# One core, four sequences: the load order at the start and the place of the turned scores are changed

**Trace summary.** How to read it: one execution, slowest core, us unless ns; L and a number is a source line. 1 busy time by engine, 2 the same in 40 slices (tenths; PEclk the granted TensorE clock), 3 DMA queues, 4 the chain that set the end, 5 groups by cost and what they waited for, 6 DMA issues and landing times.

```text
span 639.5 us, 12646 instructions
## 1 busy us (share of the span) xinstructions
PE 489.0 (76%) x4745; PEld 299.4 (47%) x4745; DVE 450.4 (70%) x1395; ACT 265.6 (42%) x450; POOL 171.9 (27%) x277
## 2 busy tenths in 40 slices
PE   0688989899988888878888778786867815746787
PEld 0547766556534344444456435453443503323455
DVE  1444436767877757675529369978999899999933
ACT  0123232264676667655774744342522103313321
POOL 0100033113532223332222532252424112222120
PEclk9958888699999899998989959667867657568689
DMA  8250014303443444241340551044121300000000
GB/s 338 59 166 1 1 35 106 58 3 100 106 102 95 101 101 100 75 108 42 79 101 3 149 131 24 2 108 91 53 51 34 75 1 2 2 0 2 1 9 17
DMA packets 42105, 42.12 MB, mean 66 GB/s; under 512 B 3747, under 2 KB 38970, under 8 KB 39614
## 3 DMA queue, kind: packets, MB, share of 16 engines
q1 hardware_dynamic: 41326, 36.66, 24.2%
q10 hardware_dynamic: 720, 4.66, 1.8%
HBM read 24.68 MB, written 16.26 MB: 64 GB/s over the span
## 4 chain that ended last, share of the span: by engine, by line
PE 44%; DVE 38%; ACT 7%; DMA 4%; issue 4%; POOL 1%; SPq 1%; POOLq 0%; ACTq 0%; DVEq 0%
PE single L785 7%; DVE rowmax L1212 7%; DVE s L1247 6%; DVE m L1240 5%; DVE s L1265 5%; PE single L569 5%; DVE m L1260 5%; PE pair L669 4%; ACT PT L991 4%; PE pair L868 3%; PE pair L681 3%; PE pair L851 2%; PE pair L724 2%; PE pair L738 2%; DMA row_vectors<-in_rows 2%
## 5 line engine op out<-in xcount | busy, mean ns | idle before, releaser
L991 ACT ACTIVATE PT<-pair 128x1024 f32<-128x1024 f32 x136 | 137.1, 1024 | 85.9 <-PE pair L840 66.4
L1212 DVE TENSOR_REDUCE rowmax<-pair 128x4 f32<-128x1024 f32 x96 | 113.1, 1219 | 34.5 <-PE pair L724 34.1
L785 PE MATMUL single<-PT,V 128*9 128x256 f32 x1024 | 75.3, 414 | 7.4 <-ACT PT L991 6.1
L1372 POOL TENSOR_SCALAR mask<-s 128x1024 bf16<-128x1024 f32 x32 | 33.5, 1048 | 115.1 <-DVE s L1265 96.5
L1316 POOL TENSOR_TENSOR rstd<-ve,minus_half 128x2 f32<-128x2 f32 x36 | 25.6, 712 | 104.5 <-DVE ve L1073 103.7
L1240 DVE MAX8 m<-pair 128x8 f32<-128x256 f32 x128 | 45.3, 416 | 10.8 <-PE pair L820 10.5
L559 PE MATMUL single<-ident,natural 128*128 128x128 f32 x112 | 25.7, 314 | 35.4 <-DVE natural L1083 30.8
L1247 DVE MATCH_REPLACE8 s<-m,pair 128x256 f32<-128x256 f32 x128 | 51.5, 414 | 0.0
L1265 DVE MATCH_REPLACE8 s<-m,s 128x256 f32<-128x256 f32 x128 | 50.9, 408 | 0.0
L1260 DVE MAX8 m<-s 128x8 f32<-128x256 f32 x128 | 44.7, 410 | 0.0
L903 ACT CAST negmax<-single 16x256 bf16<-16x256 f32 (+1 forms) x48 | 17.1, 356 | 60.5 <-PE single L770 60.5
(11 more groups left out here) (161 smaller groups left out, 932.7 us busy)
## 6 DMA issues: line engine op xcount, KB each, us to landing
arena<-parts_scratch SPq DMA_DIRECT2D x40, 384.0 KB, 5.3
parts_scratch<-arena SPq DMA_DIRECT2D x40, 192.0 KB, 2.3
parts_scratch<-arena SPq DMA_DIRECT2D x40, 128.0 KB, 1.9
parts_scratch<-arena SPq DMA_DIRECT2D x40, 64.0 KB, 1.7
weights<-in_mats ACTq DMA_DIRECT2D x1, 1664.0 KB, 7.5
weights<-in_mats ACTq DMA_DIRECT2D x1, 1412.5 KB, 10.5
weights<-in_mats SPq DMA_DIRECT2D x1, 1280.0 KB, 6.3
gates<-gates_scratch SPq DMA_DIRECT2D x4, 320.0 KB, 7.3
```

What stands on the lines that cost most here:

```text
L785: mm = pe.matmul(single(out_key)[VQ * c:VQ * c + VC, 0:T], V[s][:, k * H + h, :], PT[e][:, c % 2, k, :], start=(k == 0), stop=(k == NT - 1 ...
L991: nc.scalar.activation(PT[e][:, :, :, :].rearrange("p a b t -> p a (b t)"), pair(key)[:, :, :], ACT.Exp, scale=SCALE).then_inc(pair_done(k ...
L1212: nc.vector.tensor_reduce(maxima_of(s, a, j // n)[:, :, :, j % n].rearrange("q t p -> q p t"), pair(key)[:, :, :].rearrange("q p (t k) -> ...
```

**Timings so far.**

| what | value |
|---|---|
| median of three runs | 640.38 us (632.48 to 648.41) |
| the profiled execution's own time | 641.39 us |
| its span, first to last instruction | 639.5 us |
| mean granted TensorE clock | 0.84 |
| TensorE busy | 489.0 us (76%) |
| VectorE busy | 450.4 us (70%) |
| ScalarE busy | 265.6 us (42%) |
| GpSimd busy | 171.9 us (27%) |

**Reference program.**

```python
# L0: softmax attention to the context, then three routed experts and a gate
q = layer_norm(x) @ Wq;  k = ctx @ Wk;  v = ctx @ Wv
evidence = softmax(q @ k.T * 128**-0.5) @ v
combined = concat([nx, evidence, anchor])
routed = sum_e softmax(combined @ router_W + router_b)[e] * expert_e(combined)
x = x + sigmoid(gate(combined)) * (routed @ out_w + out_b)
# L1, L2 self, L2 cross: 16 heads of width 8, full softmax over 256 keys
x = x + softmax(q @ k.T / sqrt(8)) @ v @ Wp + bp        # L1; L2 twice in this manner
x = x + gelu(h @ mlp_w1 + b1) @ mlp_w2 * gate_mlp       # L2
# L3: windows of 64 keys; then the 16 best of 256 keys; then SwiGLU
x = x + windowed_attention(h) * g_msa
top_s, top_i = top_k(q @ k.T / sqrt(8), 16);  x = x + softmax(top_s) @ v[top_i] @ w_co * g_mca
x = x + (silu(a) * b) @ w_m2 * g_mlp
```

**Patch.** At the start, SyncE issues the identity and the context of sequence 0 right behind its `x`, and the conditions and row vectors after that. ScalarE issues the small matrices, then `cols`, and issues the two big groups (`mod` 1664 KB, `l0` 1412.5 KB) only once `x` and the context of sequence 0 have landed. VectorE's preparations become three steps (`conds`, `idents`, `rows`) that stand in its order behind `apply` of sequence 0's first norm, and TensorE's first instruction no longer waits for the cast identity.

In the three full attentions, `scores_T` of head pairs 0, 1 and 2 stand behind `scores` of head pairs 5, 6 and 7. The first `values` step stands right behind the turning of the second group of maxima. All order strings and buffer assignments are new; of them only one line is shown.

```diff
@@ -120,15 +120,18 @@
                 steps.append(("scores", a, j))
                 if j == HP // 2 - 1:
                     steps += [("max_parts", a, 0), ("maxT", a, 0)]
-            steps += [("max_parts", a, 1), ("maxT", a, 1)]
-            for j in range(HP):
+                if j >= HP // 2 + 1:
+                    steps.append(("scores_T", a, j - HP // 2 - 1))
+                if j == HP - 1:
+                    steps += [("max_parts", a, 1), ("maxT", a, 1), ("values", a, 0)]
+            for j in range(HP // 2 - 1, HP):
                 steps.append(("scores_T", a, j))
-                if j >= 2 and j % 2 == 0:
+                if j % 2 == 0:
                     steps.append(("values", a, j // 2 - 1))
             steps.append(("values", a, HP // 2 - 1))
         return steps + [("out_natural", a), ("out_turn", a), ("project", a)]
 
-    steps = norm(LN_L0) + [("l0_qkv",)] + [("products",)] * (s == 0)
+    steps = norm(LN_L0) + [("conds",), ("idents",), ("rows",)] * (s == 0) + [("l0_qkv",)] + [("products",)] * (s == 0)
     steps += [("l0_scores",), ("l0_v",), ("stats", LN_KV), ("l0_normalise",), ("apply", LN_KV), ("l0_probs_turn",), ("l0_evidence",),
               ("l0_router",), ("l0_router_norm",), ("l0_hidden", 0), ("l0_hidden", 1), ("turn", LN_KV),
               ("l0_experts",), ("l0_gate",), ("l0_routed_turn",), ("l0_out",), ("ones_rows",)]
@@ -147,7 +150,7 @@
             "window_values", "top", "top_T", "out_natural", "out_turn", "project", "gelu", "mlp2", "swiglu", "swiglu_up", "mlp3"}
 ACT_STEPS = {"turn", "l0_qkv", "l0_scores", "l0_probs_turn", "l0_evidence", "l0_router", "l0_hidden", "l0_routed_turn", "l0_v",
              "l0_gate", "qkv", "v", "maxT", "scores_T", "windows_T", "top_T", "values", "window_values", "out_turn", "gelu", "swiglu"}
-DVE_STEPS = {"stats", "apply", "products", "l0_scores", "l0_normalise", "l0_router", "l0_router_norm", "l0_hidden", "l0_experts",
+DVE_STEPS = {"conds", "idents", "rows", "stats", "apply", "products", "l0_scores", "l0_normalise", "l0_router", "l0_router_norm", "l0_hidden", "l0_experts",
              "l0_out", "scores", "windows", "top", "rest", "out_natural", "project", "mlp2", "swiglu", "swiglu_up", "mlp3"}
 POOL_STEPS = {"stats", "project", "mlp2", "mlp3", "max_parts", "qkv", "split1", "split2", "ones_rows", "rest"}
 SP_STEPS = {"qkv", "split1", "split2", "stack_read", "maxT", "store"}
 ORDERS = {
     "pe":
-        "00121000201010001012100101012231020011312212110030300000203201032003000120011200031011212021310110313010222032"
...
+        "01010001101010000110010102101010123221212100020200032002303001220110132030211100031211011202311103011011331012"
...
 }
@@ -359,8 +363,8 @@
         cols_loaded, ident_loaded, rows_loaded, conds_loaded = (sem(f"{n}_loaded") for n in ("cols", "ident", "rows", "conds"))
         group_loaded = {g: sem(f"{g}_loaded") for g in MATS}
         tanh_all_done, silu_all_step, mods_step = sem("tanh_all_done"), sem("silu_all_step"), sem("mods_step")
-        gates_written, const_set, psum_zeroed, split_step, rows_spread, pool_const = (
-            sem(n) for n in ("gates_written", "const_set", "psum_zeroed", "split_step", "rows_spread", "pool_const"))
+        gates_written, const_set, ident_cast, psum_zeroed, split_step, rows_spread, pool_const = (
+            sem(n) for n in ("gates_written", "const_set", "ident_cast", "psum_zeroed", "split_step", "rows_spread", "pool_const"))
 
         PER_SEQ = ("x_loaded", "c_loaded", "gates_loaded", "stored", "norm_step", "rstd_done", "xn_done", "l0_step", "router_exp",
                    "tanh0_done", "x_updated", "part_done", "left_done", "scratch_written", "stacked", "ones_set", "max_step",
@@ -368,7 +372,6 @@
         S = {n: [sem(f"{n}{s}") for s in range(B)] for n in PER_SEQ}
 
         CONSTS = 2
-        IDENTS = 1
         MODS_STEPS = 5
         POOL_CONSTS = 1 + B
 
@@ -506,11 +509,10 @@
                 sp.dma_start(cx[s], ins["ctx"][s].rearrange("(t p) c -> p t c", p=128)).then_inc(S["c_loaded"][s], 16)
 
             load_x(0)
+            sp.dma_start(ident[:, :], ins["ident"]).then_inc(ident_loaded, 16)
+            load_context(0)
             sp.dma_start(cond_all[:, :], ins["cond_all"]).then_inc(conds_loaded, 16)
-            sp.dma_start(ident[:, :], ins["ident"]).then_inc(ident_loaded, 16)
-            sp.dma_start(cols[:, :], ins["cols"]).then_inc(cols_loaded, 16)
             sp.dma_start(rowf[0][:, :], ins["rows"]).then_inc(rows_loaded, 16)
-            load_context(0)
             for s in range(1, B):
                 load_x(s)
                 load_context(s)
@@ -764,6 +766,8 @@
 
             def max_turn(s, a, g):
                 key = (s, "maxT", a, g)
+                if a == A_L1:
+                    pe.wait_ge(ident_cast, 1)
                 pe.wait_ge(S["max_step"][s], max_parts_done(a, g))
                 single_is_free(key)
                 for t in range(NT):
@@ -886,7 +890,7 @@
                 pe.wait_ge(*pair_taken((s, "swiglu_up")))
                 natural((s, "mlp3"), [(hid3[s][:, i, :], w("l3_w2", i * C, C)) for i in range(4)], "l3_b2", twosb)
 
-            pe.wait_ge(const_set, CONSTS + IDENTS)
+            pe.wait_ge(const_set, CONSTS)
             pe.wait_ge(pool_const, POOL_CONSTS)
             follow(pe_order, dict(
                 turn=norm_turn, l0_qkv=l0_qkv, products=products, l0_scores=l0_scores, l0_probs_turn=l0_probs_turn,
@@ -1041,7 +1045,11 @@
                     lo, n = GROUP_AT[g], group_cols(g)
                     act.dma_start(W[:, GROUP_HOME[g]:GROUP_HOME[g] + n], ins["mats"][:, lo:lo + n]).then_inc(group_loaded[g], 16)
 
-            load_matrices("early", "mod", "l0")
+            load_matrices("early")
+            act.dma_start(cols[:, :], ins["cols"]).then_inc(cols_loaded, 16)
+            act.wait_ge(S["x_loaded"][0], 16)
+            act.wait_ge(S["c_loaded"][0], 32)
+            load_matrices("mod", "l0")
             act.wait_ge(conds_loaded, 16)
             nc.scalar.activation(tanh_all[:, :], cond_all[:, :], ACT.Tanh, scale=0.5).then_inc(tanh_all_done, 1)
             load_matrices("l1", "l2")
@@ -1287,23 +1295,30 @@
             def mlp3_out(s):
                 update(s, (s, "mlp3"), "l3m", 0.5)
 
+            def conditions(s):
+                dve.wait_ge(conds_loaded, 16)
+                dve.wait_ge(tanh_all_done, 1)
+                nc.vector.scalar_tensor_tensor(out=silu_all[:, :], in0=tanh_all[:, :], scalar=1.0, in1=cond_all[:, :],
+                                               op0=ALU.add, op1=ALU.mult).then_inc(silu_all_step, 1)
+                dve.wait_ge(silu_all_step, 1)
+                nc.vector.tensor_scalar(silu_all[:, :], silu_all[:, :], 0.5, None, ALU.mult).then_inc(silu_all_step, 1)
+                for i in range(B):
+                    nc.vector.tensor_copy(condB[i][:, :], cond_all[:, i:i + 1].to_broadcast([128, 128])).then_inc(silu_all_step, 1)
+
+            def identity_cast(s):
+                dve.wait_ge(ident_loaded, 16)
+                nc.vector.tensor_copy(identb[:, :], ident[:, :]).then_inc(ident_cast, 1)
+
+            def rows_split(s):
+                dve.wait_ge(rows_loaded, 16)
+                split_rows(0, 0)
+
             nc.vector.memset(onesb[:, :], 1.0).then_inc(const_set, 1)
             nc.vector.memset(twosb[:, :], 2.0).then_inc(const_set, 1)
             for e in range(NONE_):
                 nc.vector.memset(SINGLE[e][:, :], 0.0).then_inc(psum_zeroed, 1)
-            dve.wait_ge(conds_loaded, 16)
-            dve.wait_ge(tanh_all_done, 1)
-            nc.vector.scalar_tensor_tensor(out=silu_all[:, :], in0=tanh_all[:, :], scalar=1.0, in1=cond_all[:, :],
-                                           op0=ALU.add, op1=ALU.mult).then_inc(silu_all_step, 1)
-            dve.wait_ge(silu_all_step, 1)
-            nc.vector.tensor_scalar(silu_all[:, :], silu_all[:, :], 0.5, None, ALU.mult).then_inc(silu_all_step, 1)
-            dve.wait_ge(ident_loaded, 16)
-            nc.vector.tensor_copy(identb[:, :], ident[:, :]).then_inc(const_set, 1)
-            for s in range(B):
-                nc.vector.tensor_copy(condB[s][:, :], cond_all[:, s:s + 1].to_broadcast([128, 128])).then_inc(silu_all_step, 1)
-            dve.wait_ge(rows_loaded, 16)
-            split_rows(0, 0)
             follow(dve_order, dict(
+                conds=conditions, idents=identity_cast, rows=rows_split,
                 stats=norm_stats, apply=norm_apply, products=products_out, l0_scores=l0_max, l0_normalise=l0_normalise,
                 l0_router=l0_router_max, l0_router_norm=l0_router_norm, l0_hidden=l0_silu, l0_experts=l0_route,
                 l0_out=l0_update, scores=maxima, windows=window_maxima, top=top_16, rest=rest_16,
```

(50 more changed lines are left out.)

**Effect.** The edit cost 3.9% of the run time.

The changed kernel takes 662.25 us (659.5 to 677.53, four runs) against 640.93 us for the kernel before beside it. The ratio is 1.0393, with a 95% interval of 1.0333 to 1.0452; by the medians it is 21 us slower. Ratios and intervals here leave out executions that took over 1.5% longer than the fastest of their kernel; medians with their ranges hold all.

What follows compares the result with a forecast made beforehand. The prediction took the start as bound by loads and VectorE's fixed order, with a chain of full engines behind it. It summed 640.4 - 7 - 3 - 3 to about 627 us, range 613 to 641 us.

Steps and rivals of the forecast that it cites:

- VectorE takes up `x` of sequence 0 early: Kernel start: VectorE begins `x` of sequence 0 at about 6 us, some 11 us earlier; not itself counted as the gain.
- The product with the conditions starts at 18 to 20 us: First layer: the product all else waits for starts at 18 to 20 us, not 26.01 us; worth about 7 us.
- What the front is worth reaches the end nearly whole: Behind the front: one chain of full engines carries the front's gain of about 7 us nearly whole to the end.
- The interleaving shortens VectorE's waits for scores, 3 us: Full attentions: turned scores between the last scores feed ScalarE earlier and fill waits; 3 us of gain.
- Sequence 3 alone at the end shortens the drain, 3 us: Last 49 us: orders ending with sequence 3 alone shorten the drain if the others finish earlier; 3 us of gain.
- The way to the other side: Attentions and top-16: PSUM pairs held, VectorE's score wait up by half, sequence 3 late; 654 us. Slower by over 2%: 0.06.

**Why the prediction was wrong.**

It forecast 627 us from three gains, 7 us at the front, 3 us from the interleaving and 3 us from a shorter drain. The kernel takes 662.25 us. None of the three came; two separate losses are the cause of the outcome. The front (the load order and VectorE's preparation steps), put alone into the kernel before, took it from 637.03 to 648.78 us (ratio 1.0196): VectorE's new order puts the splitting of the row vectors behind a norm whose load lands at 21.8 us. The new orders, put alone into the kernel before, gave a ratio of 1.0263: their merge, the order in which each engine takes the steps of the four sequences, makes the top-16 stage, in which VectorE is full, about 10 us longer.

**VectorE takes up `x` of sequence 0 early: right.** Expected at about 6 us, measured at 4.05 us, against 16.95 us before.

**The product with the conditions starts at 18 to 20 us: wrong, and this is the first step that failed.** It started at 31.58 us, against 26.01 us before. The prediction asked when the loads land, and not what stands ahead of the consuming step on its engine. The `mod` matrices that it named had landed at 13.9 us. But the digits of VectorE's new order put the norm of sequence 3 ahead of the splitting of the row vectors, and the load of that sequence's `x` landed at 21.8 us, 15.33 us after its issue. With the split moved ahead of those norms, and nothing else changed, TensorE started the product at 24.00 us, VectorE read it out at 36.45 us and not at 44.03 us, and two of the four runs took 649.35 and 651.45 us, against 659.5 to 663.05 us for three of the four of the changed kernel. The product was still no earlier read out than before (35.64 us), since the small DMAs that spread the rows then landed late (the last took 9.61 us amid the bulk loads), and since its matmuls ran at the slower pace told of below.

That waiting agrees with the Trainium skill, "DMA: Bandwidth & Descriptors", section "Issuing engines are not separate DMA queues", by which DMAs issued from different engines run on the same 16 DMA engines and interleave. The trace shows it as the 9.61 us amid the loads against 1.78 us behind them.

**The product's own length was taken as fixed: 2.8 us off, by no fault of the change.** From the first matmul to the read-out it took 12.45 us, against 9.63 us before. Its first 28 matmuls took 6.11 us against 3.29 us. So the 8.4 us by which the product is read out later are 5.6 us of late start and 2.8 us of slow matmuls. The slow matmuls come and go between executions: with TensorE's order of before, and only ScalarE's order and the buffers changed, the same 28 took 5.97 us, and that kernel is as fast as the one before (636.59 us).

**What the front is worth reaches the end nearly whole: right in mechanism with the old orders, with the other sign.** With the front alone, the product was read out 9.4 us later, the first top-16 step began 7.6 us later and the span was 7.7 us longer. With the new orders the traces do not show it: moving the split brought the read-out forward by 7.6 us but the first top-16 step by 0.9 us only, though the whole became about 11 us shorter.

**The interleaving shortens VectorE's waits for scores, 3 us: wrong.** They rose from 34.1 to 50.2 us between 100 and 460 us. The prediction counted the turned scores as work that fills waits. What makes the waits longer was not isolated: they grew when the turned scores alone were moved between the scores in the old merge (34.9 to 93.7 us over the whole run), and also when they alone were put back behind the scores in the new merge (62.9 to 76.8 us). Nor is the wait by itself the loss: with the new orders alone the top-16 stage began no later than before (372.9 against 374.9 us).

**Sequence 3 alone at the end shortens the drain, 3 us: it did not, and what it moved out of the drain went into the full stage.** The drain behind VectorE's last top-16 step took 36.0 us against 33.5 us, with less work in it (7.6 against 13.1 us on VectorE). Its granted clock was 0.60 against 0.95, and within each merge the drain is shorter the higher its clock; at about the same clock the drain of one sequence is the shorter one (30.9 us at 0.83 against 36.3 us at 0.86). So the idea looks right, and the lower clock took the gain back; why the clock was lower in the tail of one sequence no run shows. The prediction put the other side of the same merge at nothing. In every kernel with the new merge the top-16 stage takes 240 to 246 us with 228.8 to 228.9 us of VectorE's work in it, in every kernel with the old merge 228 to 232 us with 220.2 to 221.6 us:

| kernel, one profiled execution of each (us) | stage begins | stage takes | VectorE's work in it | drain | its clock |
|---|---|---|---|---|---|
| before | 374.9 | 231.1 | 220.26 | 33.5 | 0.95 |
| before, ScalarE's order and buffers changed | 375.6 | 229.0 | 220.80 | 31.3 | 0.99 |
| before, with the front of the change | 382.5 | 228.4 | 221.56 | 36.3 | 0.86 |
| before, turned scores between the scores | 455.3 | 231.4 | 220.21 | 31.3 | 0.99 |
| new orders alone | 372.9 | 240.6 | 228.75 | 32.5 | 0.78 |
| new orders alone, other buffers | 388.3 | 241.5 | 228.89 | 32.5 | 0.78 |
| the same, turned scores behind the scores | 407.0 | 245.5 | 228.84 | 30.5 | 0.83 |
| changed kernel, row vectors split early | 375.6 | 240.8 | 228.79 | 30.9 | 0.83 |
| changed kernel | 376.5 | 245.0 | 228.90 | 36.0 | 0.60 |

VectorE fills 93 to 97% of the stage in all of them, so its work is nearly the whole length. With the new orders alone, sequence 1 reaches the stage 23 us earlier and sequence 3 40 us later; 5.5 us of VectorE's work that ran behind the stage before now run in it, and 3 us more are left when it begins. That the orders cost is shown by the timed runs, and that the stage is longer by the traces; that the late sequence 3 is what moves the work is read from them and was not isolated by a run. The trace of the new orders alone is of its fastest run and shows 6.5 of the about 17 us for which the ratio stands; the rest is not traced.

**The way to the other side** was named (the wait grows by half, sequence 3 arrives late and alone, 654 us) and is half of what happened. The wait did grow by half, but was not the loss. The sum is not complete either: 640.4 + 17 - 7 is 650.4 us, and the late sequence 3 has no price of its own. It was given a chance of 0.06, too little for a change that rewrites every order, and it kept the front's 7 us as a gain where the front lost 8.4 us.

**Point that stays open:** what the place of the turned scores is worth in a merge made for it. Moved between the scores in the old merge, they took the kernel from 636.59 to at least 708.82 us, with TensorE waiting 32.7 us for the DMA of the maxima; put back behind the scores in the new merge, they took it from 656.72 to 686.02 us. In the traces both losses arise almost wholly ahead of the top-16 stage. Each place was moved only within a merge made for the other.

**What to carry to other kernels.**

When loads are reordered on engines with fixed orders, follow the last consumer: list what stands ahead of it on its own engine and when the load of each of those lands; a wait for an unrelated late load costs as much as one for a late load of the step's own. In a pipeline of several sequences that ends in a stage where one engine is full, count that engine's work inside the stage; a merge that brings one sequence ahead and leaves another behind can move work into it, from ahead and from behind. The place of a step and the merge around it have to be changed and judged together: moving the turned scores alone cost 30 us in one merge and 72 us in the other.

**What the runs showed of the hardware that was not expected.**

The granted clock in the profile did not show the slow product. Windows of the kernel before, over its first 28 and the next 14 matmuls of the product (stretch, length, busy us (x instructions) of TensorE, its weight loads, VectorE, ScalarE and GpSimd, then granted clock, DMA share, GB/s):

```profile
26.00:29.20 3.20, 3.20 (x30) 3.19 (x28) 0.00 (x0) 0.59 (x1) 0.00 (x0) 0.96 0.00 0
29.20:32.00 2.80, 2.80 (x15) 2.80 (x16) 0.00 (x0) 0.00 (x0) 0.00 (x0) 0.50 0.00 0
```

And of the changed kernel, over its first 28:

```profile
31.60:37.60 6.00, 6.00 (x29) 6.00 (x29) 0.00 (x0) 0.00 (x0) 0.00 (x0) 1.00 0.00 0
```

Before, 28 matmuls took 3.29 us (118 ns each) at a granted clock of 0.96, and the next 14 took 3.13 us (224 ns each) at 0.50, the level of 1.2 GHz. In the changed kernel the first 28 took 6.11 us (218 ns each), the pace of the lower level, in a stretch whose row reads 1.00. The same holds for other matmuls of the changed kernel. Equal ones (128x256, f32), up to 24 us and then between 52 and 96 us, both at a row of 1.00 (busy, mean ns):

```profile
L611 PE MATMUL single<-cT,weights 128*128 128x256 f32 x4 | 2.1, 634 | 0.0
L611 PE MATMUL single<-cT,weights 128*128 128x256 f32 x2 | 0.6, 379 | 0.0
```

In the kernel before the same matmuls take 634 ns where the row reads 0.50. The trace of the changed kernel has no record of the clock ahead of 45.1 us, that of the kernel before none ahead of 25.5 us, and the row reads 1.00 where there is none. So a 1.00 at the start of a profile is no proof of full pace; the mean duration of equal matmuls is.

The slow product does not need an idle TensorE ahead of it. In the changed kernel TensorE had stood idle for 18 us. With the new orders alone it had been busy for 4.50 of the 6 us ahead, and before for 4.74 of 6 us. Yet with the new orders alone the 28 matmuls took 5.97 us, and so they did in the kernel before with only ScalarE's order and the buffers changed (third line), where TensorE had been busy for 3.16 of the 3.5 us up to 23.5 us:

```profile
25.52 5.97 PE L590 MATMUL pair<-silu_all,weights 128*128 128x4 f32 x28
31.36 3.13 PE L593 MATMUL pair<-cond_all,weights 128*128 128x4 f32 x14
23.61 5.97 PE L573 MATMUL pair<-silu_all,weights 128*128 128x4 f32 x28
```

By the Trainium skill, "TensorE: Matmul & The Clock Gate", section "What's actually happening", an idle array falls to 1.2 GHz and a busy one is given 2.4 GHz. The slow product behind 18 us of idleness agrees with that. The slow one behind a busy stretch does not, nor does the fall to 0.50 in the kernel before, amid work without a pause; there the measurements decide, and what set the clock in them stays open.

Small DMAs amid bulk loads were also slower than expected: 2.8 KB landed in 9.61 us with the matrices and contexts under way, in 1.78 us without.
